# An expert stage with the inner layer computed turned, on weights copied to a ring

## What was changed

The 512 inner columns are computed turned: four pieces of the first matrix are the weights that TensorE loads, and the turned rows stream through them, so that `h_t` comes out directly, and the four turning operations and the tile `h` go. Two pieces share a PSUM bank; ScalarE moves the first two out with bias and Relu (two instructions of 128x128), VectorE the other two with an add and a maximum (again two). The bias becomes a column for each piece (`b1` is 128x8x4 in place of 128x8x512). GpSimd copies the slot's first matrix (128x512) to one of four fixed tiles (`w1_own`), which TensorE reads without a register. The pipeline is one turn shorter, and the number of unrolled turns stays 12.

```diff
@@ buffers
         xs = [new(f"xs{m}", [P, D]) for m in range(UNROLL)]
+        w1 = [new(f"w1_own{m}", [P, M0]) for m in range(UNROLL)]
         xs_t = [new(f"xs_t{m}", [P, P]) for m in range(2)]
-        h = [new(f"h{m}", [P, M0]) for m in range(2)]
         h_t = [new(f"h_t{m}", [P, CH, P]) for m in range(2)]
...
@@ -777,11 +777,11 @@
                     wait(sp, xt_done, t.n - UNROLL + 1)
                     row = number(sp, row_i, t, dummy + (idle - 1) * P)
                     sp.dma_start(xs[t.m][:, :], io.sorted[bass.ds(row, P), :]).then_inc(loaded[t.m], 16)
-                if t := j.tile(5):
+                if t := j.tile(4):
                     sp.wait_ge(y_ready, t.n + 1)
                     sp.dma_start(plane(io.y.rearrange("(t p) d -> t p d", p=P), t.n), y[t.m][:, :]).then_inc(stored[t.m], 16)
 
-            run_turns(sp, step, 5, tiles=SLOTS, ahead=4)
+            run_turns(sp, step, 4, tiles=SLOTS, ahead=5)
             for m in range(UNROLL):
                 sp.wait_ge(stored[m], 16 * SLOTS // UNROLL)
             sp.wait_ge(keep.ffn_loaded, 80)
@@ -795,65 +795,88 @@
 
             ahead = {}
 
+            def hidden(t, half):
+
+                for c in range(2 * half, 2 * half + 2):
+                    mm = pe.matmul(ps[:, 2 + 2 * half + t.m % 2, c % 2 * P:(c % 2 + 1) * P],
+                                   w1[t.m][:, c * P:(c + 1) * P], xs_t[t.m % 2][:, :], start=True, stop=True)
+                return mm
+
             def step(j):
                 if t := j.tile(3):
+                    pe.wait_ge(w1_ready, t.n + 1)
+                    pe.wait_ge(xt_ready, t.n + 1)
+                    wait(pe, first_ready, t.n - 1)
+                    hidden(t, 0).then_inc(first_done, 1)
+                    wait(pe, second_ready, t.n - 1)
+                    hidden(t, 1).then_inc(second_done, 1)
+                if t := j.tile(4):
                     expert = ahead.pop("expert") if ahead else number(pe, expert_i, t, E0 - 1)
-                    pe.wait_ge(xt_ready, t.n + 1)
-                    wait(pe, h_ready, t.n - 1)
-                    pe.matmul(ps[:, 2 + t.m % 2, :], xs_t[t.m % 2][:, :],
-                              keep.w1[:, bass.ds(expert, 1), :].rearrange("p o n -> p (o n)"),
-                              start=True, stop=True).then_inc(h_done, 1)
-                if t := j.tile(5):
-                    expert = number(pe, expert_i, t, E0 - 1)
                 if t := j.tile(2):
                     pe.wait_ge(loaded[t.m], 16 * (t.q + 1))
                     wait(pe, xt_ready, t.n - 1)
                     pe.transpose(ps[:, t.m % 2, 0:P], xs[t.m][:, :], w("ident")).then_inc(xt_done, 1)
                 if t := j.tile(4):
-                    pe.wait_ge(h_ready, t.n + 1)
-                    wait(pe, ht_ready, t.n - 1)
-                    for c in range(CH):
-                        mm = pe.transpose(ps[:, 4 + t.m % 2, c * P:(c + 1) * P], h[t.m % 2][:, c * P:(c + 1) * P], w("ident"))
-                    mm.then_inc(ht_done, 1)
-                if j.m < UNROLL - 1 and (t := Turn(j.q, j.m + 1, SLOTS).tile(3)):
-                    ahead["expert"] = number(pe, expert_i, t, E0 - 1)
-                if t := j.tile(5):
-                    pe.wait_ge(ht_ready, t.n + 1)
+                    pe.wait_ge(first_ready, t.n + 1)
+                    pe.wait_ge(second_ready, t.n + 1)
                     wait(pe, y_ready, t.n - 1)
                     for c in range(CH):
                         mm = pe.matmul(ps[:, 6 + t.m % 2, 0:D], h_t[t.m % 2][:, c, :],
                                        keep.w2[:, bass.ds(expert, 1), c, :].rearrange("p o n -> p (o n)"),
                                        start=(c == 0), stop=(c == CH - 1))
                     mm.then_inc(y_done, 1)
-
-            run_turns(pe, step, 5, tiles=SLOTS, ahead=4)
+                if j.m < UNROLL - 1 and (t := Turn(j.q, j.m + 1, SLOTS).tile(4)):
+                    ahead["expert"] = number(pe, expert_i, t, E0 - 1)
+
+            run_turns(pe, step, 4, tiles=SLOTS, ahead=5)
+
+        @block.gpsimd
+        def _(pool):
+            pool.wait_ge(tables_ready, 1)
+            pool.wait_ge(keep.ffn_loaded, 80)
+
+            def step(j):
+
+                if t := j.tile(1):
+                    expert = number(pool, expert_i, t, E0 - 1)
+                    wait(pool, second_done, t.n - UNROLL + 1)
+                    pool.wait_ge(tables_ready, 1)
+                    pool.tensor_copy(w1[t.m][:, :],
+                                     keep.w1[:, bass.ds(expert, 1), :].rearrange("p o n -> p (o n)")).then_inc(w1_ready, 1)
+
+            run_turns(pool, step, 4, tiles=SLOTS, ahead=5)
 
         @block.scalar
         def _(act):
-            act.wait_ge(pads_ready, 1)
+            act.wait_ge(start_ready, 1)
             zero_pads(act, range(1, E0, 2))
-            act.wait_ge(best_ready, 1)
+            act.wait_ge(start_ready, 2)
             act.activation(shifted[:, :, :], shifted[:, :, :], ACT.Exp).then_inc(exp_ready, 1)
 
             def step(j):
+                if t := j.tile(3):
+                    expert = number(act, expert_i, t, E0 - 1)
+
+                    act.wait_ge(first_done, t.n + 1)
+                    wait(act, y_done, t.n - 1)
                 if t := j.tile(2):
                     act.wait_ge(xt_done, t.n + 1)
-                    wait(act, h_done, t.n - 1)
+                    wait(act, second_done, t.n - 1)
                     act.activation(xs_t[t.m % 2][:, :], ps[:, t.m % 2, 0:P], ACT.Copy).then_inc(xt_ready, 1)
-                if t := j.tile(4):
-                    act.wait_ge(ht_done, t.n + 1)
-                    wait(act, y_done, t.n - 1)
-                    act.activation(h_t[t.m % 2][:, :, :].rearrange("p c n -> p (c n)"), ps[:, 4 + t.m % 2, :],
-                                   ACT.Relu).then_inc(ht_ready, 1)
-
-            run_turns(act, step, 5, tiles=SLOTS, ahead=4)
+                if t := j.tile(3):
+                    for c in range(2):
+                        last = act.activation(h_t[t.m % 2][:, c, :], ps[:, 2 + t.m % 2, c * P:(c + 1) * P], ACT.Relu,
+                                              bias=keep.b1[:, bass.ds(expert, 1), c])
+                    last.then_inc(first_ready, 1)
+
+            run_turns(act, step, 4, tiles=SLOTS, ahead=5)
 
         @block.vector
         def _(dve):
             chain = Chain(dve, chain_b)
             link = chain.link
             dve.memset(zeros[:, :], 0.0)
-            dve.tensor_copy(pad_i[:, :], keep.base[0:1, :]).then_inc(pads_ready, 1)
+            dve.tensor_copy(pad_i[:, :], keep.base[0:1, :]).then_inc(start_ready, 1)
 
             link(dve.tensor_tensor(count[:, :], keep.base[:, :], w("region"), ALU.subtract))
             link(dve.tensor_tensor(fills[:, :, :], spread(count[:, :], 2, TILES), spread(w("tile_rows"), 1, E0), ALU.is_gt))
...
@@ -897,18 +920,20 @@
             def step(j):
                 if t := j.tile(3):
                     expert = number(dve, expert_i, t, E0 - 1)
-                    dve.wait_ge(h_done, t.n + 1)
-                    wait(dve, ht_done, t.n - 1)
-                    dve.tensor_tensor(h[t.m % 2][:, :], ps[:, 2 + t.m % 2, :],
-                                      keep.b1[:, bass.ds(expert, 1), :].rearrange("p o n -> p (o n)"), ALU.add).then_inc(h_ready, 1)
-                if t := j.tile(5):
+                    dve.wait_ge(second_done, t.n + 1)
+                    wait(dve, y_done, t.n - 1)
+                    for c in range(2, CH):
+                        last = dve.tensor_scalar(h_t[t.m % 2][:, c, :], ps[:, 4 + t.m % 2, (c - 2) * P:(c - 1) * P],
+                                                 keep.b1[:, bass.ds(expert, 1), c], 0.0, ALU.add, ALU.max)
+                    last.then_inc(second_ready, 1)
+                if t := j.tile(4):
                     expert = number(dve, expert_i, t, E0 - 1)
                     dve.wait_ge(y_done, t.n + 1)
                     wait(dve, stored[t.m], 16 * t.q)
                     dve.tensor_tensor(y[t.m][:, :], ps[:, 6 + t.m % 2, 0:D],
                                       keep.b2[:, bass.ds(expert, 1), :].rearrange("p o n -> p (o n)"), ALU.add).then_inc(y_ready, 1)
 
-            run_turns(dve, step, 5, tiles=SLOTS, ahead=4)
+            run_turns(dve, step, 4, tiles=SLOTS, ahead=5)
 
 
 LINKS_C = 10
@@ -1527,7 +1552,7 @@
         "routed_w2": np.ascontiguousarray(f["L1_ffn_W2"].reshape(E1 // 2, P, D).transpose(1, 0, 2)).reshape(P, -1),
         "w1": np.ascontiguousarray(f["L0_ffn_W1"].transpose(1, 0, 2)),
         "w2": np.ascontiguousarray(f["L0_ffn_W2"].reshape(E0, CH, P, D).transpose(2, 0, 1, 3)),
-        "b1": np.ascontiguousarray(np.broadcast_to(f["L0_ffn_b1"][None], (P, E0, M0))),
+        "b1": np.ascontiguousarray(f["L0_ffn_b1"].reshape(E0, CH, P).transpose(2, 0, 1)),
         "b2": np.ascontiguousarray(np.broadcast_to(f["L0_ffn_b2"][None], (P, E0, D))),
     }
 
@@ -1547,7 +1572,7 @@
         with ExitStack() as experts:
```

(10 more changed lines are left out.)

## The program it belongs to

```python
logits = x_flat @ w_gate + b_gate
probs = softmax(logits)
route_p, route_idx = max(probs), argmax(probs)
h = einsum('nd,edm->enm', x_flat, W1) + b1[:, None, :]   # m = 512
h = relu(h)
y = einsum('enm,emd->end', h, W2) + b2[:, None, :]
out = y[route_idx, arange(n)] * route_p[:, None]
```

## The kernel as it stood

| | value |
|---|---|
| median of three runs | 881.2 us |
| profiled execution, its own time | 879.54 us |
| its span | 877.7 us |
| mean granted TensorE clock | 0.935 of full speed |
| PE busy over the span | 780.7 us (89%) |
| PEld (weight loads) | 531.3 us (61%) |
| DVE | 646.2 us (74%) |
| ACT | 416.0 us (47%) |
| POOL | 362.9 us (41%) |
| PE busy from 440 to 460 us | 18.16 of 20.00 us, clock 1.00 |
| DVE, ACT, POOL busy from 440 to 460 us | 7.06, 5.96, 0.00 us |

### One profiled run, no edit

The page is one execution under the profiler, slowest core; times in us unless marked ns, Lnnn a source line. Parts: engine busy times, 40 slices in busy tenths (PEclk is TensorE's granted clock), DMA queues, the critical chain, the costliest instruction groups (busy, mean ns, idle before and its releaser), DMA issues. The chain is left out here.

```text
span 877.7 us, 24514 instructions
## 1 busy us (share of the span) xinstructions
PE 780.7 (89%) x7789; PEld 531.3 (61%) x7790; DVE 646.2 (74%) x2210; ACT 416.0 (47%) x1072; POOL 362.9 (41%) x388
## 2 busy tenths in 40 slices
PE   6899999999999999862989985799999999999984
PEld 4566666666666666540766663466666666666663
DVE  2768888888888888864333334679999999999883
ACT  3355555555555555420332322555665665665641
POOL 1234444444444444420000003456656656656530
PEclk9999999999999999965999995879999999999975
DMA  5452111111110001002111111001111111111000
GB/s 185 132 210 70 31 32 32 32 30 30 30 30 27 25 26 30 13 19 62 54 45 48 45 43 33 22 23 32 35 44 30 33 42 30 33 42 31 27 21 16
DMA packets 53946, 38.92 MB, mean 44 GB/s; under 512 B 6784, under 2 KB 51840, under 8 KB 53120
## 3 DMA queue, kind: packets, MB, share of 16 engines
q1 hardware_dynamic: 50544, 26.08, 10.1%
q10 hardware_dynamic: 1296, 7.91, 2.6%
q0 software_dynamic: 2048, 4.20, 1.6%
HBM read 26.10 MB, written 12.06 MB: 43 GB/s over the span
## 5 line engine op out<-in xcount | busy, mean ns | idle before, releaser
L557 POOL TENSOR_TENSOR e<-e,row_max 128x1024 f32<-128x1024 f32 x32 | 60.8, 1901 | 176.6 <-DVE row_max L684 176.6
L1239 POOL TENSOR_TENSOR q_heads<-xq_t,head_scaled 128x512 f32<-128x512 f32 x64 | 66.8, 1065 | 86.5 <-ACT xq_t L1197 86.5
L1046 PEld LDWEIGHTS ps_c<-e_c,v_heads_c 64*64 64x64 f32 x2048 | 70.7, 142 | 29.9 <-issue 23.4
L1246 POOL DMA_INDIRECT y_in<-mid_y,idx x32 | 31.3, 979 | 135.2 <-DVE idx L1260 130.2
L1046 PE MATMUL ps_c<-e_c,v_heads_c 64*64 64x64 f32 x2048 | 83.8, 231 | 0.8 <-DVE v_heads_c L1292 0.8
L1068 PE MATMUL ps_c<-q_heads,xk_t 128*128 128x512 f32 x128 | 75.1, 674 | 2.2 <-POOL q_heads L1239 1.6
L503 ACT ACTIVATE g<-ps 128x512 f32<-128x512 f32 x64 | 38.2, 597 | 79.8 <-PE ps L376 79.7
L174 ACT ACTIVATE n_log<-n_var 128x2 f32<-128x2 f32 (+2 forms) x74 | 15.1, 204 | 112.6 <-DVE n_var L197 107.1
L550 POOL TENSOR_TENSOR k_heads<-k_t,weights 128x1024 f32<-128x1024 f32 x32 | 60.9, 1904 | 17.3 <-ACT k_t L508 16.5
L376 PE MATMUL ps<-x_t,wqk 128*128 128x128 f32 x512 | 65.1, 280 | 1.2 <-ACT wqk L487 0.7
L1243 POOL TENSOR_TENSOR e_c<-e_c,row_max_c 128x1024 f32<-128x1024 f32 x32 | 60.7, 1897 | 7.9 <-DVE row_max_c L1274 7.9
(11 more groups left out here) (211 smaller groups left out, 1944.2 us busy)
## 6 DMA issues: line engine op xcount, KB each, us to landing
w<-in_w ACTq DMA_DIRECT2D x2, 2048.0 KB, 8.4
mid_x<-x SPq DMA_DIRECT2D x64, 64.0 KB, 1.6
xs<-mid_sorted SPq DMA_DIRECT2D x40, 64.0 KB, 1.8
mid_y<-y SPq DMA_DIRECT2D x40, 64.0 KB, 1.6
x_t<-in_x_t SPq DMA_DIRECT2D x32, 64.0 KB, 1.8
ctx_t<-in_ctx_p SPq DMA_DIRECT2D x32, 64.0 KB, 2.1
x_nat<-in_x SPq DMA_DIRECT2D x32, 64.0 KB, 2.0
b<-in_b ACTq DMA_DIRECT2D x1, 2048.0 KB, 8.6
```

The costliest lines, as they stand in the source:

```text
L557: pool.tensor_tensor(e[t.m % 2][:, :, :], e[t.m % 2][:, :, :], spread(row_max[t.m % 2][:, :], 2, S), ALU.subtract).then_inc(sub_ready, 1)
L1046: mm = pe.matmul(mix_ps[b][half * S:(half + 1) * S, :], v_heads[rows, half, h * HALF * HD:(h + 1) * HALF * HD], e[t.m][rows, half * HALF + ...
L1239: pool.tensor_tensor(q_heads[:, r, :, :], spread(xq_t[:, r, :], 1, HALF), spread(head_scaled[:, :], 2, S), ALU.mult).then_inc(qexp_ready, 1)
```

## Timing with the edit

The edit saved 2.7% of the run time.

The changed kernel takes 856.3 us (median of four runs, 851.2 to 857.9) against 880.2 us before (875.6 to 881.3): a ratio of 0.973, with a 95% interval of 0.969 to 0.978. The profiled execution, 851.15 us with a span of 849.3 us, is the fastest of the four. It granted TensorE a mean clock of 0.939, the other three 0.933, and the stages behind the change took 348.5 us in it (500.8 to 849.3) against 352.6 us in the profile before (525.1 to 877.7). So the stage itself, read from the one profiled execution of each kernel, is the measure from here on. It lasts from the first transpose of token rows to the end of the last `y`: 411.2 to 525.1 us before, 113.9 us, and 411.4 to 500.8 us after, 89.4 us. That is 24.5 us less, about as much as the difference of the medians (23.9 us).

The account below looks back on a forecast made before the run. TensorE was taken to bound the kernel where the change acts: 2.77 - 2.3 = 0.47 us for each of 40 slots, about 19 us, plus 1 us from less filling and draining, gave 861 us, range 852 to 873 us.

Parts of the forecast that it names:

- a turn of 2.77 us: TensorE's mean loop turn before the change, over 40 slots; forecast to shrink to about 2.3 us, saving 0.47 us a slot.
- 2.09 us of passes: TensorE's turn after the change without gaps: 0.99 us first product, 0.11 us transpose, 0.99 us second product.
- 0.2 us of gaps: Allowance in TensorE's new turn for issue gaps that the loop's registers and waits cost it.
- The step that failed: Took the four turning operations and the waits around them off TensorE's turn, leaving 0.2 us for issue gaps.
- the price of the turning operations: In the TensorE turn of 2.72 us, the four turning operations take 0.76 us until the second product, 0.16 us of it issue.
- The price was 0.99 us each: On TensorE, the first product in four pieces of two passes was priced like the second product, at 0.99 us.
- VectorE as a partial loss: Part of the gain may be lost to VectorE, which loads two registers and evicts three times in a turn.
- SyncE's two transfers: Part of the gain may be lost to SyncE's two transfers in the shorter turn; no size given.
- The path to a slower kernel: GpSimd's register load, waits and copy take 3.0 us a turn, TensorE waits, kernel about 890 us; slower had chance 0.06.
- the bound of 1.07 us: Upper bound for GpSimd's 128x512 copy, from its product of that shape; with a register load under 2.3 us.
- The clock stayed at full speed: TensorE's clock was forecast to stay at full speed since TensorE remains nearly always busy.

## Review

### Why the prediction was right in its time and wrong in its cause

**The main cause is the register load that TensorE no longer makes, more than the four turning operations it no longer runs.** The expert stage fell from 113.9 to 89.4 us. With only the copy to the ring put into the kernel before, which takes one of two register loads per slot off TensorE and leaves every matmul pass in place, the stage took 96.9 us (17.0 us less, kernel 864.2 us). With the first product turned but a second, unread register load put back on TensorE, it took 103.3 us (10.6 us less, kernel 866.6 us). Added last, the two are worth 13.9 and 7.5 us. The copy is the means: TensorE reads the fixed ring without a register.

**The time.** Forecast were 861 us, 852 to 873 us, from a turn of 2.77 us that shrinks to 2.3 us: 2.09 us of passes and 0.2 us of gaps. Measured were 856.3 us and a turn of 2.17 us, (2.77 - 2.17) x 40 = 24 us against the 19 us of the forecast. (The 2.77 us count up to the second pass of the last product, at 520.3 us; from product to product, 412.16 to 519.89 us, it is 2.76 us.) That the time came so near is in part luck: the passes after the change are 1.89 us, not 2.09, and the gaps are 0.28 us, not 0.2, and about half of them are VectorE's, since with one load less on VectorE the loop's turn was 2.03 us.

**The step that failed.** The prediction booked the saving to the four turning operations and left 0.2 us a turn "for the issue gaps that the loop's registers and waits cost TensorE today". It read one turn of 2.72 us and took 0.76 us of it as the price of the turning operations. Their passes take 0.44 us until the next product when nothing else holds the queue, as the run with the copy alone shows, and the last turn of each pass of the loop in the kernel before too (467.60 to 468.04 us). The rest were gaps that the register loads leave: in the rows of TensorE's instruction queue a load takes 0.30 us, and a register operation with it 0.15 us in the median. In the turn that the prediction read, TensorE's queue begins a load at 464.8 us and its register operation at 465.1 us, reaches the second product's own register operations at 465.5 us, and that product starts at 465.64 us, though its passes could have followed at 464.88 + 0.44 = 465.32 us. One pass of the loop before, from `y` to `y` on VectorE:

```profile
446.33 0.29 DVE L908 TENSOR_TENSOR y<-ps_b,b 128x128 f32<-128x128 f32 x1 [0.58 <-PE ps_b L824]
...
450.15 0.29 DVE L908 TENSOR_TENSOR y<-ps_b,b 128x128 f32<-128x128 f32 x1 [1.66 <-PE ps_b L824]
...
452.87 0.29 DVE L908 TENSOR_TENSOR y<-ps_b,b 128x128 f32<-128x128 f32 x1 [1.02 <-PE ps_b L824]
...
455.52 0.29 DVE L908 TENSOR_TENSOR y<-ps_b,b 128x128 f32<-128x128 f32 x1 [0.96 <-PE ps_b L824]
...
457.82 0.29 DVE L908 TENSOR_TENSOR y<-ps_b,b 128x128 f32<-128x128 f32 x1 [0.58 <-PE ps_b L824]
```

The four turns take 11.49 us, a mean of 2.87 us, for passes that add up to 2.30 us. So 0.57 us a turn was gaps, not 0.2 us, and with one load instead of two and the same passes they were gone. The gaps follow the number of loads: the first turn of a pass, which can have no number loaded a turn early and so makes three loads, takes 3.82 us, the next two with two loads 2.72 and 2.65 us, and the last, with one load, 2.30 us. The loop's branch alone is not the cause: with the copy alone the first turn of a pass has a branch and one load, and its products follow each other at 2.30 us.

**The new first product costs what the second one does, as assumed, but both were priced 0.10 us too high.** The price was 0.99 us each; both run at 0.89 us from start to start where nothing holds them, and TensorE's floor is 0.89 + 0.11 + 0.89 = 1.89 us.

**VectorE as a partial loss was right, and it is the new bound.** The prediction named VectorE's two register loads and three evictions as a place where part of the gain may go. They do set the turn now: 0.61 + 0.29 us of work and gaps of 0.40 and 0.72 us with the loads are 2.02 us at best, and four turns of the loop take 8.70 us (446.11 to 454.81), 2.17 us each. With half of the second product left out the loop kept that beat and the stage stayed at 88.5 us. With one register load taken from VectorE it fell to 85.2 us, and TensorE, at 1.89 us inside a pass of the loop, was the bound again. The two halves of the change alone add up to 17.0 + 10.6 = 27.6 us and together give 24.5 us; the missing 3.1 us fit the 4.2 us that VectorE gave back with one load less. SyncE's two transfers, which the prediction also named, took nothing: TensorE waited for rows only once, ahead of the first slot.

VectorE's queue is the dearer one for this: the register operation of a load takes 190 ns there and 151 ns on TensorE, a ratio of 1.26. The Trainium skill, "Advanced Engine Details and Errata", section "Clock Domains", gives the sequencers 0.96 GHz on VectorE and 1.2 GHz on the others, which is 1.25; the trace agrees.

**GpSimd was no danger.** The path to a slower kernel, a GpSimd turn of 3.0 us, did not come: the copy takes 0.62 us, not the bound of 1.07 us that a product of that shape gave. GpSimd waits for TensorE in 36 of 40 turns, all but the first four, for which ring tiles are free. The two engines also did not slow each other: the copy stayed between 0.61 and 0.68 us, VectorE's eviction between 340 and 352 ns, and its eviction of `y`, the same in both kernels, took 291 to 293 ns with GpSimd idle and 290 to 293 ns with the copies. The Trainium skill, "SBUF — State Buffer", section "Who interferes with whom", says that a VectorE instruction with at most one SBUF input, outside the two-port modes, does not contend with GpSimd; VectorE reads PSUM here, with at most a bias from SBUF, and these times agree.

**The rest of the change is small.** The smaller bias (16 KB in place of 2 MB) did not move the start of the stage: 411.2 us before, 411.4 us after. The clock stayed at full speed (2.4 GHz, a granted clock of 1.00 from 430 to 490 us) in the loop before and after, as forecast; TensorE was busy for 54.7 of these 60 us before and 58.1 us after.

### What to carry to other kernels

In a loop whose busy engine is fed with addresses from registers, count the register loads on its queue beside its instructions: here one load less was worth more than four turning passes less, and a load that nothing read cost 13.9 us in 40 turns. Look at the turns one by one: the unrolled turns of the kernel before, with the same passes and two loads a turn in the mean, took 2.30 to 2.51 us, and the worst turn was the first of each pass of the loop, with 3.82 us. Whether more unrolled turns in a pass would have won a part of the gain was not tried. An idle engine that copies the chosen data to a fixed place takes the load over, for 0.62 us of its own time. Then look at the queue of the next engine: VectorE, busy for only 25.0 of 60 us in the loop, set the turn with its own two loads.

### What the runs showed of the hardware that was not expected

A single register load in the middle of TensorE's turn cost nothing (2.30 us a turn, no gap between slots, with the four turning operations kept). A second one in the same turn cost 0.57 us in the mean in the kernel before (2.87 against 2.30 us). In the changed kernel, where the turn with one load is VectorE's 2.17 us, it cost 0.42 us (2.59, from four turns of 10.36 us from 443.51 to 453.87), and 0.70 us against the 1.89 us of TensorE's own passes. So the cost is not a sum of load times: TensorE's queue goes through its loads one after another, ahead of the passes, and what costs is the part by which it falls behind them. That is read from the queue's times in single turns; how far ahead the queue can run was not measured.

In the changed kernel the load that is left shows only at the start of a pass of the loop. The first turn can't have its number loaded a turn early, so the queue makes two loads in it, at 457.7 and 459.4 us, and TensorE's next first product comes at 460.29 us, though the second product ahead of it, at 0.89 us from start to start, would have let it begin at 458.94 + 0.89 = 459.83 us. With one load less on VectorE the four turns of a pass were 1.89, 1.90, 2.09 and 2.24 us.

A wait's releaser can mislead: VectorE's gap of 0.72 us before its eviction is put down to issue in one turn and to TensorE in the next, and it stayed at 0.72 us when half of TensorE's second product was taken away.
